# The output phase of a fused FFN, attention, FFN kernel: other engines and an earlier time for the first blocks' split, and a later weight load

## The edit

ScalarE copies block 0 to its high part inside the last attention step, and GpSimd subtracts there, into a part of `query_c`, which now lives on through the output phase. In the output phase VectorE adds the halves first, makes the low part of block 1 and adds the quarters; GpSimd makes the low parts of blocks 2 to 7 and waits for the quarters. The multiplication of the last step follows block 2 and not block 1. TensorE ends the attention phase with ten products whose result nobody reads. The weights of the second FFN are loaded after the last store.

```diff
@@ attention_phase, GpSimd, after the last step
+                pool.wait_ge(part_ready, KD)
+                pool.tensor_tensor(parts[1], sums.at[:, :, tokens(0)], parts[0].bitcast(F32), ALU.subtract).then_inc(part_ready, 1)
                 sums.multiply(pool, STEPS - 2)
@@ attention_phase, TensorE
                 times_v(STEPS - 1, 1, NG - 1)
+                keep_running(pe, coarse[0][:, :], key_a[1][half_rows(0, 0, A_ROWS), 0:P], key_a[1][half_rows(0, 0, A_ROWS), 0:512], 10)
@@ attention_phase, ScalarE
+                def high_part(k):
+
+                    act.wait_ge(sums.stored, 16 * (STEPS - NQB + 1))
+                    act.activation(parts[0][:, k, :], sums.at[:, k, tokens(0)], ACT.Copy).then_inc(part_ready, 1)
...
+                            if s == STEPS - 1 and g == 1 and e % GROUP == GROUP - 1:
+                                high_part(e // GROUP)
@@ output_phase
         def low(eng, b):
 
-            eng.wait_ge(ahi_ready, b + 1)
-            if b >= AT:
+            eng.wait_ge(ahi_ready, b)
+            if b > AT:
                 eng.wait_ge(y_ready, b - AT + 1)
...
                 sums.store(sp, H - 1, tokens(NQB - 2), sums.late_stored)
-                for dst, src, loaded in more:
-                    sp.dma_start(dst, src).then_inc(loaded, 16)
                 sums.copy_sum(sp, LAST)
...
                 sums.store(sp, H - 1, tokens(NQB - 1), sums.late_stored)
+                for dst, src, loaded in more:
+                    sp.dma_start(dst, src).then_inc(loaded, 16)
...
-                for b in range(NQB):
-                    if b == 0:
-                        act.wait_ge(sums.stored, 16 * (LAST - 1))
+                act.wait_ge(sums.stored, 16 * (LAST - 1))
+                for b in range(1, NQB):
...
                 pool.wait_ge(alo_ready, 1)
-                for b in range(1, NQB):
+                pool.wait_ge(sums.total_ready, LAST + 2)
+                for b in range(2, NQB):
                     low(pool, b)
...
-                    pe.wait_ge(alo_ready, b + 1)
+                    if b > 0:
+                        pe.wait_ge(alo_ready, b)
...
+                    hi, lo = (at_hi[b % AT], at_lo[b % AT]) if b > 0 else parts
...
-                low(dve, 0)
                 sums.add_halves(dve, LAST)
+                low(dve, 1)
                 sums.add_quarters(dve, LAST)
...
-                    if b == 1:
+                    if b == 2:
                         sums.multiply(dve, LAST)
```

More of the change, by code:

```diff
@@ L1091, in multiply, with attention_phase @@
         eng.tensor_tensor(self.wide[:, :], self.total[0:DK, :], self.wide[:, :], ALU.mult).then_inc(self.result_ready, 1)
-def attention_phase(nc, sem, ident, v_all, scratch, sums, first_keys, probs, reload, first, area, w):
+def attention_phase(nc, sem, ident, v_all, scratch, sums, first_keys, probs, reload, first, area, query_c, parts, w):
     with ExitStack() as ctx:
@@ L1098, in attention_phase @@
         key_a, key_b = [[keys, sb(f"key_{name}1", [P, T // 2], F32R)] for keys, name in zip(first_keys, "ab")]
-        query_a, query_c = first.query_a, sb("query_c", [P, T], F32R)
+        query_a = first.query_a
         key_c, query_b = area[:, 2 * QB:2 * QB + T // 2], [area[:, AREA - QB:AREA], area[:, 0:QB]]
@@ L1148, in attention_phase @@
         qc_loaded, first_qc = [sem(f"qc_loaded{n}") for n in range(2)], sem("first_qc")
-        late_v, late_copied = sem("late_v"), sem("late_copied")
+        late_v, late_copied, part_ready = sem("late_v"), sem("late_copied"), sem("part_ready")
         v_ready, table_loaded = sem("v_ready"), sem("table_loaded")
@@ L1498, in _, with output_phase @@
                 steps(body)
-def output_phase(nc, sem, x_all, norm, w, reload, x_reload, sums, more):
+def output_phase(nc, sem, x_all, norm, w, parts, reload, x_reload, sums, more):
     stats, at = norm[0], sums.at
@@ L1565, in _ @@
                         for k in range(KD):
-                            last = three_products(pe, y_ps[b % Y][:, j, :], at_hi[b % AT][:, k, tok], at_lo[b % AT][:, k, tok], w["o_hi"][:, k, :], w["o_lo"][:, k, :],
+                            last = three_products(pe, y_ps[b % Y][:, j, :], hi[:, k, tok], lo[:, k, tok], w["o_hi"][:, k, :], w["o_lo"][:, k, :],
                                                   k == 0, k == KD - 1)
@@ L1647, in macaron_kernel @@
         reload = [[part] for part in early[0:2]] + [[part] for part in back[0:2]] + [[early[2], back[2]], [early[3], back[3]]]
-        attention_phase(nc, sem, ident, v_all, scratch, sums, first_keys, probs, reload, first, area, w)
+        both = ctx.enter_context(ExitStack())
+        query_c = both.enter_context(nc.sbuf_tensor("query_c", [P, T], F32R))
+        parts = [query_c[:, n * KD * QB:(n + 1) * KD * QB].rearrange("p (k t) -> p k t", k=KD) for n in range(2)]
+        attention_phase(nc, sem, ident, v_all, scratch, sums, first_keys, probs, reload, first, area, query_c, parts, w)
         again.update({n: home[:, 0:KD * 2 * I].rearrange("p (a b) -> p a b", a=KD) for n, home in (("gu_hi", early_sb["query_a"]), ("gu_lo", area))})
-        output_phase(nc, sem, x_again, norm, again, (o_reload, 16 * len(OUT_W)), (x_reload, 16 * X_PARTS), sums, [(again[n].bitcast(F32), dram[n], ffn_reload) for n in ("gu_hi", "gu_lo")])
+        output_phase(nc, sem, x_again, norm, again, parts, (o_reload, 16 * len(OUT_W)), (x_reload, 16 * X_PARTS), sums, [(again[n].bitcast(F32), dram[n], ffn_reload) for n in ("gu_hi", "gu_lo")])
+        both.close()
         ffn_phase(nc, sem, "_2", x_again, norm, ident, (ffn_reload, 16 * len(FFN_W)), again, out, None, None)
```

## What the kernel has to compute

```python
x = x + 0.5 * ffn(layernorm(x))      # both matrices of the FFN quantised blockwise to FP4 values
x = x + attn(layernorm(x))           # 16 heads of 16 channels, 4096 tokens
x = x + 0.5 * ffn(layernorm(x))

# attn, its end, which is where the change acts:
out = einsum('bhqk,bhkd->bhqd', softmax(scores), V)
out = out.transpose(0, 2, 1, 3).reshape(b, s, d) @ Wo.T
```

## Where the time went without the edit

| what | us |
|---|---|
| time, median of 3 runs (3764.03 to 3766.96) | 3764.41 |
| the profiled execution, its time / its span | 3765.0 / 3763.2 |
| last partial sums copied by ScalarE in the attention phase | 3474.10 to 3474.70 |
| last products of the attention phase on TensorE, 32 in a row | 3470.40 to 3474.04 |
| starts of two score products of 512 columns, one after the other | 3469.84, 3470.07 |
| output phase's products on TensorE, first and last start | 3477.4, 3503.2 |
| loads of the second FFN's weights (1408 KB each), issue to landing | 6.5 and 10.2 |
| last store of the attention result, its issue | 3493.44 |
| idle time of TensorE before the second FFN's first product | 16.4 |
| first product of the second FFN waits for GpSimd's `dst`, done | 3519.74 |

### Profiler output for the unedited kernel

The page is one execution under the profiler, slowest core; times in us unless marked ns, Lnnn a source line. Parts: engine busy times, 40 slices in busy tenths (PEclk is TensorE's granted clock), DMA queues, the critical chain, the costliest instruction groups (busy, mean ns, idle before and its releaser), DMA issues. The chain is left out here.

```text
span 3763.2 us, 73546 instructions
## 1 busy us (share of the span) xinstructions
PE 3653.3 (97%) x28144; PEld 2485.6 (66%) x28144; DVE 3116.2 (83%) x5242; ACT 2531.5 (67%) x4814; POOL 1103.4 (29%) x904
## 2 busy tenths in 40 slices
PE   3998999999999999999999999999999999999799
PEld 3997666666666666666666666666666666665698
DVE  7996888888888888888888888888888888885798
ACT  4664567766776667766677667766677667766465
POOL 5990122222222222222222222222222222222597
PEclk9999999999999999999999999999999999999899
DMA  3004310101010101010101010100000000012000
GB/s 132 18 20 170 97 36 14 20 14 20 13 21 13 21 12 21 13 21 13 21 13 21 12 20 13 21 13 19 15 18 16 18 15 19 16 24 79 19 19 23
DMA packets 245853, 105.74 MB, mean 28 GB/s; under 512 B 172800, under 2 KB 216224, under 8 KB 244512
## 3 DMA queue, kind: packets, MB, share of 16 engines
q1 hardware_dynamic: 240880, 97.34, 10.7%
q10 hardware_dynamic: 4656, 4.10, 0.4%
HBM read 63.80 MB, written 32.51 MB: 26 GB/s over the span
## 5 line engine op out<-in xcount | busy, mean ns | idle before, releaser
L1462 DVE TENSOR_REDUCE tops<-coarse 128x1 f32<-128x512 f32 x4048 | 2472.0, 683 | 484.1 <-PE coarse L1320 484.1
L1451 ACT ACTIVATE x_all<-fine 128x512 f32<-128x512 f32 x4096 | 2061.5, 625 | 788.2 <-PE fine L1341 788.1
L1341 PE MATMUL fine<-query_a,key_a 48*128 48x512 f32 x4096 | 1574.3, 428 | 0.3
L1341 PE MATMUL fine<-query_c,area 64*128 64x512 f32 x4096 | 1487.3, 393 | 0.0
L1341 PE MATMUL fine<-area,key_b 33*128 33x512 f32 x4096 | 1486.8, 392 | 0.0
L1320 PE MATMUL coarse<-key_a,query_a 48*128 48x512 f32 x4078 | 1422.5, 417 | 8.0 <-PEq L841 7.3
L1320 PEld LDWEIGHTS coarse<-key_a,query_a 48*128 48x128 f32 x4078 | 716.2, 185 | 496.1 <-issue 220.0
L1350 PE MATMUL o_ps<-x_all,vh 128*32 128x512 f32 x8192 | 984.8, 598 | 0.0
L1341 PEld LDWEIGHTS fine<-area,key_b 33*128 33x128 f32 x4096 | 763.6, 187 | 74.2
L1341 PEld LDWEIGHTS fine<-query_a,key_a 48*128 48x128 f32 x4096 | 751.9, 184 | 70.1 <-ACT x_all L1451 10.2
L1341 PEld LDWEIGHTS fine<-query_c,area 64*128 64x128 f32 x4096 | 756.6, 185 | 39.9
(11 more groups left out here) (207 smaller groups left out, 2879.8 us busy)
## 6 DMA issues: line engine op xcount, KB each, us to landing
area<-scratch_q SPq DMA_DIRECT2D x256, 64.0 KB, 2.0
area<-neg_max SPq DMA_DIRECT2D x1024, 0.5 KB, 2.0
query_a<-scratch_q SPq DMA_DIRECT2D x256, 32.0 KB, 1.8
key_b<-scratch_k SPq DMA_DIRECT2D x32, 256.0 KB, 3.5
x_all<-in_L_attn_X SPq DMA_DIRECT2D x4, 1024.0 KB, 12.4
spilled_x<-x_all SPq DMA_DIRECT2D x32, 128.0 KB, 1.7
scratch_q<-p_s_lo SPq DMA_DIRECT2D x16, 256.0 KB, 2.3
scratch_k<-p_s_lo SPq DMA_DIRECT2D x16, 256.0 KB, 2.9
```

The costliest lines, as they stand in the source:

```text
L1341: return pe.matmul(fine[i % 2][:, r, :], keys, query, start=at == 0, stop=at == CHUNKS - 1)
L1451: act.activation(probs[:, i % RING, r, :], fine[i % 2][:, r, :], ACT.Exp).then_inc(probs_ready, 1)
L1462: dve.tensor_reduce(tops[n][:, idx // KB, idx % KB:idx % KB + 1], bank, AX.X, ALU.max).then_inc(tops_ready, 1)
```

## Timing with the edit

New time over old: 0.9987, so close to no change.

The changed kernel takes 3757.82 us, the kernel before 3762.39 us in the same comparison (medians of 20 executions each; the 3764.41 us quoted earlier is the median of three). The ratio is 0.9987, with a 95% interval of 0.9981 to 0.9993: a gain of about 4.6 us that is clear of noise, and less than 0.2%.

A forecast was written before the change was run, and what follows sets the result against it. VectorE was taken to set the output phase's end. Its three operations save 6.2 us, less 0.6 for idle products and block 2's wait, some 5.6; copies may cost 0.2. Forecast 3759.0 us, range 3755.8 to 3762.6.

The forecast's parts named there:

- The main cause: Output phase: VectorE, hardly ever idle, sets the end; its early add, copy and add run slowly while GpSimd makes low parts.
- the 6.2 estimated: VectorE's add, copy and add at the output phase's start: 0.7, 0.45 and 0.7 us, so about 6.2 us go.
- run meanwhile: Output phase, TensorE: block 0's products run while VectorE makes the total, ready near 3480.0 and not 3485.87.
- The load's later place: Second FFN's weights: load issued near 3490, landing some 10 us later, ahead of the FFN's first product; no gain counted.
- The term that was too small: Ten idle products ending the attention phase, 0.23 us apart: output phase opens at about 3476.3, costing VectorE only 0.3 us.
- The wait for block 2: VectorE in the output phase: 0.3 us more waiting for block 2, whose low part GpSimd begins later.
- The copies of block 0 in the last attention step: Last attention step: these copies may cost 0.2 us.
- The way to end slower: Copies hold up last step's score products; GpSimd's six later low parts limit TensorE, near 3767; slower by over 0.2%: 0.04.
- 6.2 - 0.6 = 5.6 us: Output phase: 6.2 us from VectorE's three operations, less 0.3 for the idle products and 0.3 waiting for block 2.

## Afterwards

### Why the prediction was right, and where its sum was off

The forecast was 3759.0 us, 3755.8 to 3762.6, most likely within 0.2%: the kernel takes 3757.82 us, against 3762.39 for the kernel before in the same comparison. A gain of 5.4 us was forecast from the 3764.41 us then known; it is 4.6 us, ratio 0.9987 (0.9981 to 0.9993). That the time came within 1.2 us is in part luck: the gain was put 0.8 us too large, and the time it was taken from was 2.0 us above the median of twenty.

**The main cause** of the gain is the one named: VectorE, which set the end of the output phase, was held up by GpSimd's low parts. While GpSimd worked through them, VectorE's add, copy and add of the partial sums took 2.75, 2.48 and 2.78 us. In the changed kernel they take 0.68, 0.41 and 0.68, 6.24 us less, just the 6.2 estimated. That it is GpSimd, and not the weight load that ran at the same time, two runs show: with GpSimd's wait as the only edit to the old kernel the three took 0.68, 0.41 and 0.68 us beside a load at 409 GB/s, and with the load put back to its early place in the changed kernel they stayed at that. The Trainium skill says so in "SBUF — State Buffer", section "Who interferes with whom": VectorE and GpSimd share one pair of ports, which an instruction with two SBUF inputs or a two-port copy cannot have while GpSimd reads, whereas DMA contends with no compute engine. The traces agree: some 2.1 us more on each of the three, none with the load, and VectorE's adds with one input in PSUM take 1.2 us with GpSimd at work or without.

**That the gain arrives needs the other parts.** The prediction let block 0's products "run meanwhile" and counted the load's move only as harmless. With GpSimd's wait alone the old kernel took 3762.12 us against 3762.94 (0.9997, 0.9987 to 1.0007): the total came 6.2 us sooner, but VectorE stood 2.22 us for block 0's products and 3.43 us for a 2 KB transfer behind the load, and the stage, from the last copy of the partial sums to the last statistics, fell only from 35.24 to 33.94 us. With the load moved as well it took 32.95 us: VectorE then waited 5.9 us for TensorE, which began 3.35 us into the stage, ran block 0 at a granted clock of 0.50, 1.2 GHz, and went without a gap to the end. (With the wait alone the clock fell only within block 0, so the step between these two runs is known to about 1 us.) The rest of the way to 30.37 us came with what that run lacked: block 0's parts made in the attention step, VectorE's new order and the idle products; block 0's products then began 2.75 us into the stage, at a granted clock of 1.00, 2.4 GHz. No run shows what the early parts and the new order are worth apart.

**The load's later place** had no price in the sum. It is worth 2.18 us: with the early load the changed kernel's stage took 32.55 us, since the sum's transfer landed after 6.7 us and not 1.7. Without this move the stage would have gained 2.69 us, about half of what was forecast. That the load would still be in time was right: its second half was issued at 3493.55 and landed 10.2 us later, and the second FFN's first product, at 3516.55, waited for GpSimd.

**The term that was too small is the idle products**, the ten at the end of the attention phase whose result nobody reads. They were charged 0.3 us, with 2.3 us for their length and the output phase open as they end. They took 2.60 us and the phase opened 0.3 us later: VectorE's first operation came 2.75 us into the stage in place of 1.97, so 0.8 us went. Against the kernel without them they cost 1.86 us of the stage, nearly all of it in the phase's opening (2.75 us in place of 0.91). Without them the granted clock stayed at 1.00, 2.4 GHz, over a gap of 1.0 us, and the kernel took 3757.02 us (0.9981 of the kernel before, 0.9972 to 0.9991; its stage 28.51 us), which is not clear of the changed kernel's 3757.82. Whether they could be dropped was never asked.

**The wait for block 2** was put 0.3 us longer than before and is 1.03 us; the multiplication, 0.4 us shorter (1.97 for 2.36), gives part of it back. It comes of GpSimd's wait: without that line the stage takes 29.69 us, 0.68 less, although the last add then takes 2.78 us, because VectorE does not wait for block 2 and its multiplication takes 0.69 us. So the order alone does what the wait is for. How much of the 0.68 us would last is open: the multiplication took from 0.69 to 2.36 us in the seven kernels, apparently by where it fell among GpSimd's low parts, and the times of the two kernels, 3758.25 and 3757.82 us, do not separate them. There is little left to gain on VectorE alone: TensorE's 8 blocks of some 2.85 us fill the phase too, and in the kernel without the line its last product ends 0.1 us before VectorE takes it.

The copies of block 0 in the last attention step cost nothing: from one copy of the partial sums to the next that step took 19.49 us before and 19.50 after. The way to end slower, with GpSimd's low parts in TensorE's way and 3767 us, came true only as one gap of 0.46 us on TensorE, the one behind VectorE's wait for block 2.

So 6.2 - 0.6 = 5.6 us were forecast and 4.87 measured in the stage. The three operations gave 6.24 us. The opening took 0.8 us in place of 0.3, and the waits for TensorE and for a high part 1.3 in place of 0.3. The rest of VectorE's work took 0.4 us more. Against these losses stand two gains that the forecast did not have: 0.7 us less waiting for the transfers of the exponentials' sum and 0.4 us less in the multiplication.

### What to carry to other kernels

Where two engines shut each other out, move the short operations that others wait for ahead of the long ones, and check whether order alone does it before adding a wait: here the stage was 0.68 us shorter without the wait. A freed engine gains only what its next supplier allows, so add up the supplier's own time for the stretch (here 8 blocks of 2.85 us on TensorE) before the sum is written down. Price a warm-up by what it holds up, and see first whether the gap it bridges would cost anything.

### What the runs showed that I had not expected

- A 2 KB transfer issued behind 2816 KB of loads landed after 6.7 us instead of 1.7, while the 32 KB store issued just ahead of them landed after 3.3 us, no later than in the changed kernel, where it took 3.7 us with no load close behind it.
- Who starts first decides: GpSimd's run of low parts made the next add 2.78 us long, but a copy that began 0.05 us before it took its usual 0.42 us, and a multiplication that fell amid five low parts took 0.69 us in one kernel and 1.97 in another.
- A gap of 1.0 us on TensorE left the granted clock at 1.00, while in the old kernel, after a gap of 3.41 us, the first 24 products ran at 0.50. The same gap does not always give the same: with GpSimd's wait as the only edit to the old kernel, the products after it began at 1.00 and fell to half clock within block 0.
